# A four-layer transformer block: query and key weights folded once, gate logits by one product of ones, the masked-values product in narrower form

### What does this kernel compute?

```python
# layer 1: cross attention, one head
kp = ctx @ Wk.T; vp = ctx @ Wv.T + bv; qp = norm(x) @ Wq.T + bq
x = x + softmax(qp @ kp.T / sqrt(128)) @ vp @ Wo.T + bo
# layer 2: self attention, 16 heads; its weights are mixed per sequence from 4 experts
h = norm(x)
logits = relu(h.mean(axis=1) @ Wg1 + bg1) @ Wg2 + bg2      # one row of 4 per sequence
weights = softmax over the top 2 of logits, 0 elsewhere
x = x + attention16(h, sum_e weights[e] * W[e]) @ Wo + bo
# layer 3: cross attention, 16 heads, masked keys get the score -60000
x = x + attention16(norm(x), ctx, where(mask == 0, -60000, scores)) @ Wo.T + bo
# layer 4: 8 experts of hidden width 256, top 2 per token
x = x + moe(norm(x))
```

### What does the change do?

Layer 1's scores are (Wq h + bq) . (Wk c), which is (Wk^T Wq h + Wk^T bq) . c. Two products at the start now make Wk^T Wq (`wqk`) and Wk^T bq once, and the scores take the transposed context itself where the projected keys stood; the key product and its eviction are gone, and the weights are stored untransposed for it. In the gate, ScalarE writes the hidden values once per sequence instead of 128 times; GpSimd multiplies them with Wg2 into 16 columns, and one product with a matrix of ones sums them over the partitions and spreads the result. In layer 3 the masked values' product was two products of 128 columns, of which every 16 held 8 values, a one, and 7 empty columns; it is now one product of the 128 value columns and one of a single column of ones, and VectorE forms the 16 denominators with an instruction of its own. `onesf` grows from 64 to 128 columns for the gate.

```diff
@@ GpSimd, cycle @@
+                    if a is not None and k == 11:
+                        gp.wait_ge(g1r_s, at(a, "g1r_s", 1))
+                        nc.gpsimd.tensor_tensor(
+                            g1w[:], g1r[:].rearrange("p (b o) -> p b o", o=1).broadcast_to([P, GROUP, E0]),
+                            ff_g2[:].rearrange("p (o e) -> p o e", o=1).broadcast_to([P, GROUP, E0]),
+                            ALU.mult).then_inc(g1w_s, 1)
                     if x is not None and k == 11:
                         gp.wait_ge(mzs, at(x, "mzs", 1))
@@ ScalarE, start and second_task @@
             act.wait_ge(fold_p, 2)
+            nc.scalar.activation(wqk[:], psX[:, 2 * P:3 * P], ACT.Copy)
             nc.scalar.activation(wvo[:], psX[:, 0:P], ACT.Copy).then_inc(fold_s, 1)
...
-                if a is not None and k == 2:
-                    act.wait_ge(ka_p, at(a, "ka_p", 1))
-                    nc.scalar.activation(ka[:, :, 0:KEYS], four(psA)[:, :, 0:KEYS], ACT.Copy).then_inc(ka_s, 1)
...
                 if a is not None and k == 10:
                     act.wait_ge(g1_p, at(a, "g1_p", 1))
-                    nc.scalar.activation(g1r[:], psA[:, 0:GROUP].rearrange("p (b o) -> p b o", o=1)
-                                         .broadcast_to([P, GROUP, P]), ACT.Relu, bias=ff_bg1[:, 0:1],
+                    nc.scalar.activation(g1r[:], psA[:, 0:GROUP], ACT.Relu, bias=ff_bg1[:, 0:1],
                                          scale=1.0 / TOK).then_inc(g1r_s, 1)
@@ VectorE, start and head_out @@
-            nc.vector.tensor_scalar(qa_b[:], xa_b[:, 0:1], float(P) ** -0.5, None, ALU.mult).then_inc(fold_s, 1)
+            nc.vector.tensor_scalar(qa_b[:], psX[:, 3 * P:3 * P + 1], float(P) ** -0.5, None, ALU.mult).then_inc(fold_s, 1)
...
                 if w == 1:
                     dve.wait_ge(ew_s, at(g, "ew_s", b + 1))
-                    M = psX[:, 2 * P:4 * P].rearrange("p (h w) -> p h w", w=16)
-                    nc.vector.tensor_tensor(mvt[:], M[:, :, 0:DH + 1], ew[:, b, :].rearrange(
-                        "p (h o) -> p h o", o=1).broadcast_to([P, HEADS, DH + 1]), ALU.mult).then_inc(os_s, 1)
+                    M = psX[:, 2 * P:3 * P].rearrange("p (h w) -> p h w", w=DH)
+                    nc.vector.scalar_tensor_tensor(out=osum[:, :, DH], in0=ew[:, b, :], scalar=psX[:, 3 * P:3 * P + 1],
+                                                   in1=O[:, :, DH], op0=ALU.mult, op1=ALU.add)
+                    nc.vector.tensor_tensor(mvt[:], M, ew[:, b, :].rearrange(
+                        "p (h o) -> p h o", o=1).broadcast_to([P, HEADS, DH]), ALU.mult).then_inc(os_s, 1)
                     dve.wait_ge(os_s, at(g, "os_s", 2 * b + 1))
-                    nc.vector.tensor_tensor(osum[:], O[:, :, 0:DH + 1], mvt[:], ALU.add).then_inc(os_s, 1)
+                    nc.vector.tensor_tensor(osum[:, :, 0:DH], O[:, :, 0:DH], mvt[:], ALU.add).then_inc(os_s, 1)
@@ TensorE @@
             mm(psX[:, 0:P], xa_w[:, 2, :], xa_w[:, 3, :]).then_inc(fold_p, 1)
+            mm(psX[:, 2 * P:3 * P], xa_w[:, 0, :], xa_w[:, 1, :])
+            mm(psX[:, 3 * P:3 * P + 1], xa_w[:, 1, :], xa_b[:, 0:1])
             mm(psX[:, P:2 * P], bvrep[:], xa_w[:, 3, :]).then_inc(fold_p, 1)
...
             def masked_v(b):

-                v = vz[1][0:KEYS, b, :, :].rearrange("p (m u) w -> p m (u w)", u=2)
-
-                for u in range(2):
-                    o = psX[:, 2 * P:4 * P].rearrange("p (m u w) -> p m u w", u=2, w=16)[:, :, u, :]
-                    mm(o, mzT[0:KEYS, b, :], v[:, :, u * (VW + 16):u * (VW + 16) + 16])
+                v = vz[1][0:KEYS, b, :, :].rearrange("p (m u) (s r) -> p m (u s) r", u=2, r=16)[:, :, 0:4:3, 0:DH]
+                mm(psX[:, 2 * P:3 * P].rearrange("p (m u r) -> p m u r", u=2, r=DH), mzT[0:KEYS, b, :], v)
+                mm(psX[:, 3 * P:3 * P + 1], mzT[0:KEYS, b, :], onesf[0:KEYS, 0:1])
...
                 if a is not None and k == 3:
-                    pe.wait_ge(ka_s, at(a, "ka_s", 1))
+                    pe.wait_ge(xas, at(a, "xas", 1))
                     for b in range(GROUP):
                         last = mm(psA[0:KEYS, b * P:(b + 1) * P], CT[a % 3][:, b, 0:KEYS], wvo[:])
...
                     for b in range(GROUP):
-                        last = mm(psA[:, b * P:b * P + KEYS], qa[:, b, :], ka[:, b, 0:KEYS])
+                        last = mm(psA[:, b * P:b * P + KEYS], qa[:, b, :], CT[a % 3][:, b, 0:KEYS])
                     last.then_inc(sa_p, 1)
...
                 if a is not None and k == 11:
-                    pe.wait_ge(g1r_s, at(a, "g1r_s", 1))
-                    for b in range(GROUP):
-                        last = mm(psA[:, b * E0:(b + 1) * E0], g1r[:, b, :], ff_g2[:])
-                    last.then_inc(lg_p[0], 1)
+                    pe.wait_ge(g1w_s, at(a, "g1w_s", 1))
+                    mm(psA[:, 0:GROUP * E0], onesf[:], g1w[:].rearrange("p b e -> p (b e)")).then_inc(lg_p[0], 1)
...
-                if a is not None and k == 2:
-                    pe.wait_ge(xas, at(a, "xas", 1))
-                    mm(four(psA)[:, :, 0:KEYS], xa_w[:, 1, :], CT[a % 3][:, :, 0:KEYS]).then_inc(ka_p, 1)
                 if a is not None and k == 3:
                     pe.wait_ge(va_s, at(a, "va_s", 1))
-                    mm(psA[:, :], xa_w[:, 0, :], XA[:].rearrange("p b t -> p (b t)")).then_inc(qa_p, 1)
+                    mm(psA[:, :], wqk[:], XA[:].rearrange("p b t -> p (b t)")).then_inc(qa_p, 1)
@@ lay_out @@
-        "xa_w": T(np.stack([f["L0_xattn_Wq"].T, f["L0_xattn_Wk"].T, f["L0_xattn_Wv"], f["L0_xattn_Wo"].T], 1)),
+        "xa_w": T(np.stack([f["L0_xattn_Wq"], f["L0_xattn_Wk"], f["L0_xattn_Wv"], f["L0_xattn_Wo"].T], 1)),
```

More of the change, by code:

```diff
@@ L165, in build @@
         ones = sb("ones", [P, P], BF16)
-        onesf = sb("onesf", [P, CELLS])
+        onesf = sb("onesf", [P, P])
         cellbase = sb("cellbase", [P, CELLS])
@@ L205, in build @@
         qa = sb("qa", [P, GROUP, P])
-        ka = sb("ka", [P, GROUP, P])
+        wqk = sb("wqk", [P, P])
         va = sb("va", [P, GROUP, P])
@@ L214, in build @@
         pooled = sb("pooled", [P, GROUP])
-        g1r = sb("g1r", [P, GROUP, P])
+        g1r = sb("g1r", [P, GROUP])
+        g1w = sb("g1w", [P, GROUP, E0])
         wc = sb("wc", [P, GROUP, 3 * P])
@@ L248, in build @@
         ew = sb("ew", [P, GROUP, HEADS])
-        mvt = sb("mvt", [P, HEADS, DH + 1])
+        mvt = sb("mvt", [P, HEADS, DH])
         osum = sb("osum", [P, HEADS, DH + 1])
@@ L353, in build @@
         qa_s = sem("qa_s", 1)
-        ka_p = sem("ka_p", 1)
-        ka_s = sem("ka_s", 1)
         va_p = sem("va_p", 1)
@@ L367, in build @@
         g1r_s = sem("g1r_s", 1)
+        g1w_s = sem("g1w_s", 1)
         lg_p = [sem(f"lg_p{i}", 1) for i in range(2)]
```

### What did one profiled run look like?

One profiled execution on the slowest core, in us unless ns is written; L12 is line 12 of the kernel. 1 busy time (PEld: TensorE's weight loads), 2 busy tenths in 40 slices (PEclk: granted clock), 3 DMA queues, 4 the chain that ended last, 5 costly groups with the idle time before them and its releaser, 6 DMA issues.

```text
span 1667.6 us, 35646 instructions
## 1 busy us (share of the span) xinstructions
PE 1461.9 (88%) x11835; PEld 997.9 (60%) x11835; DVE 1159.8 (70%) x3397; ACT 1106.1 (66%) x2975; POOL 692.0 (41%) x1202
## 2 busy tenths in 40 slices
PE   3486899989999999999999999999999774399998
PEld 2254565656565666666565666656565443399997
DVE  1454779898988989898988889888877452033333
ACT  1144787878877878878788778777777351155554
POOL 2113234444453444454544534444443423055555
PEclk9997999999999999999999999989999686699999
DMA  3000000000000000000000000000000004688774
GB/s 80 13 7 13 13 8 13 20 14 20 14 27 11 25 12 26 8 26 14 20 21 13 27 13 26 8 20 2 20 20 8 14 14 153 214 247 238 232 229 130
DMA packets 65813, 84.71 MB, mean 51 GB/s; under 512 B 18251, under 2 KB 35335, under 8 KB 65633
## 3 DMA queue, kind: packets, MB, share of 16 engines
q1 hardware_dynamic: 58720, 69.69, 14.2%
q0 software_dynamic: 6912, 12.75, 2.2%
HBM read 61.95 MB, written 24.10 MB: 52 GB/s over the span
## 4 chain that ended last, share of the span: by engine, by line
PE 61%; ACT 15%; DVE 14%; issue 5%; SPq 3%; POOL 2%; DMA 0%; DVEq 0%; POOLq 0%; ACTq 0%
PE psS L1218 24%; PE psA L1218 14%; PE psT L1455 10%; ACT pt L746 5%; PE psO L1218 4%; PE psX L1218 4%; DVE nm L1066 4%; DVE wc L1149 2%; PE psX L1489 2%; ACT pr L759 1%; PE psX L1246 1%; ACT pa L839 1%; DVE wc L1145 1%; ACT kev L799 1%; ACT pr L755 1%
## 5 line engine op out<-in xcount | busy, mean ns | idle before, releaser
L746 ACT ACTIVATE pt<-psT 128x1024 f32<-128x1024 f32 (+1 forms) x256 | 263.5, 1029 | 207.3 <-PE psT L1455 206.6
L1066 DVE TENSOR_REDUCE nm<-psS 128x4 f32<-128x512 f32 (+1 forms) x512 | 341.5, 667 | 81.4 <-PE psS L1218 78.7
L1218 PE MATMUL psS<-km,qg 32*128 32x512 f32 (+1 forms) x1024 | 297.2, 657 | 7.2 <-DVE sd L1071 7.2
L759 ACT ACTIVATE pr<-psS,nm 128x128 f32<-128x128 f32 (+1 forms) x1024 | 290.1, 381 | 0.0
L1455 PE MATMUL psT<-ident,pr 128*128 128x128 f32 (+1 forms) x2048 | 279.4, 282 | 0.0
L1455 PEld LDWEIGHTS psT<-ident,pr 128*128 128x128 f32 (+1 forms) x2048 | 242.1, 144 | 11.1 <-issue 8.1
L555 POOL TENSOR_TENSOR minus<-zerot,mv 128x1 f32<-128x1 f32 x128 | 34.6, 270 | 471.9 <-DVE mv L928 471.9
L689 POOL DMA_INDIRECT out_x<-res,where x120 | 116.5, 971 | 160.0 <-DVE res L1210 113.5
L755 ACT ACTIVATE pr<-sd 128x512 f32<-128x512 f32 (+1 forms) x256 | 159.4, 623 | 30.6 <-DVE sd L1071 30.5
L1071 DVE TENSOR_TENSOR sd<-psS,nm 128x512 f32<-128x512 f32 (+1 forms) x256 | 172.6, 674 | 8.8
L1218 PE MATMUL psO<-pt,vz 128*32 128x128 f32 (+1 forms) x4096 | 170.2, 285 | 0.3 <-ACT pt L746 0.3
(11 more groups left out here) (225 smaller groups left out, 2698.3 us busy)
## 6 DMA issues: line engine op xcount, KB each, us to landing
we<-in_experts SPq DMA_DIRECT2D x120, 257.0 KB, 3.4
rw<-sorted_rows SPq DMA_DIRECT2D x60, 260.0 KB, 2.8
sorted_rows<-empty SPq DMA_DIRECT2D x29, 260.0 KB, 2.4
X<-in_x SPq DMA_DIRECT2D x16, 256.0 KB, 2.8
ctx_in<-in_ctx SPq DMA_DIRECT2D x16, 240.0 KB, 3.0
msk_in<-in_mask SPq DMA_DIRECT2D x16, 240.0 KB, 2.7
out_x<-res,where POOLq DMA_INDIRECT x120
sorted_rows<-RW,dest POOLq DMA_INDIRECT x64, 2.6
```

Source lines behind the costliest of these rows:

```text
L746: nc.scalar.activation(pt[n % 2][0:nk], psT[0:nk].rearrange("p a (h t) -> p (a h) t", t=P), ACT.Copy).then_inc(pt_s, 1)
L759: last = nc.scalar.activation(pr[n % 2][:, 4 + r, 0:nk], score_bank(w, n, 1)[:, r * P0[w]:r * P0[w] + nk], ACT.Exp, bias=nm[w][:, n // 2, ...
L1066: nc.vector.tensor_reduce(m, src, AX_X, ALU.max, negate=True).then_inc(nm_s, 1)
L1218: return nc.tensor.matmul(out, lhsT, rhs, start=start, stop=stop, **kw)
```

### How long did it take before?

| | |
|---|---|
| time, median of 3 (lowest, highest) | 1666.91 us (1666.75, 1672.57) |
| the profiled execution: its time, its span | 1669.4 us, 1667.6 us |
| busy, share of the span | TensorE 88%, VectorE 70%, ScalarE 66%, GpSimd 41% |
| the chain that ended last | TensorE 61%, ScalarE 15%, VectorE 14%, issue 5%, GpSimd 2% |

### What was expected?

TensorE was taken to set the pace, busy 69.09 of 72.00 us per pipelined cycle. Saving 30 us, less 4 for VectorE's chain, 3 for GpSimd and a few for VectorE's load, left about 21 us: 1646 us, range 1634 to 1659.

### What happened to the run time?

Faster: a run takes 1.2% less time than it did.

The changed kernel takes 1648.01 us (median of 4; 1645.89 to 1654.99) against 1667.68 us before (median of 4): a ratio of 0.9884, 95% interval 0.9848 to 0.9919. That is 19.7 us less, in the forecast direction and within the stated range. The profiled execution took 1648.25 us, its span 1646.2 us, where the one before took 1669.4 us.

The account below looks back on a forecast made before the run.

Parts of the forecast that it names:

- 1.9 us of its work out of each of 16 groups: TensorE per group: key product 1.07, gate passes 0.70, masked values up to 0.2 us; 30 us in sixteen groups.
- about 9 us back as waits: Given back from 30 us: 4 us behind VectorE's longer chain, 3 us for GpSimd's product, a few for VectorE's load.
- three quarters: Share of the run that fifteen or so pipelined cycles of 72.00 us were taken to make up.
- its last and smallest term: Pipelined cycles: some saving turns into waits for VectorE, which has 10 us of slack per cycle; "a few" us.
- The sum of 21 us: Whole kernel: 30 - 4 - 3 - a few leaves about 21 us saved, 1646 us.
- 0.2 us of wait per group: Gate: GpSimd's product queues behind its normalisation step and comes nearly in time; perhaps 0.2 us per group, 3 us.
- 0.70 us per group: Gate: eight TensorE passes of 0.95 us together become two of some 0.25 us.
- 1.07 us for each of 16 groups: Layer 1: the key product's TensorE time goes once per group, with a 0.61 us ScalarE eviction and the wait between.
- at most 3 us less of TensorE: Masked-values product: four passes per sequence stay, weight loads set their time; at most 0.05 us from narrower data.
- some 4 us of waits: VectorE's extra instruction, 0.2 us net per sequence ahead of the reciprocal, delays TensorE on each of 21 waits.
- The prediction's way to the other side: GpSimd a microsecond late per group, 64 longer VectorE chains holding TensorE 0.3 us each: eats 35 us, gives 1672 us.

### Why was the prediction right, and what its sum had wrong?

**The main cause.** The kernel went from 1667.68 to 1648.01 us, 0.9884 of before. In the profiled executions the pipelined cycles of the first three layers, one per group of four sequences, ended 23.7 us earlier. Of these, 11.5 us came off in three cycles in which the kernel before had a VectorE instruction of 0.2 to 0.4 us held for another 2.4 us while GpSimd masked keys: they took 238.5 us together before and 227.0 us after. The narrower masked-values product with its longer VectorE chain moved VectorE's work against GpSimd's so that these holds went away; added to the gate part alone, it shortened the three cycles by 8.9 us and all cycles by 8.6 us. With the gate alone they had gone from 238.5 to 236.0 us already, nearly all of it in the third, where the granted clock was 0.94 before and 0.98 with the gate. Another 6.6 us came off before the pipeline was full, 3.1 us while it drained, and 2.5 us in the ten other full cycles.

**The mechanism of the prediction: right in the filling and draining, wrong in the full cycles.** The prediction had TensorE set the pace, took 1.9 us of its work out of each of 16 groups (30 us), and gave about 9 us back as waits. The work did go: TensorE's busy time fell by 33.3 us. The cycles take up 83% of the span before (1384.81 of 1667.6 us), where three quarters had been read, and a full one 75.67 us. But in a full cycle at the upper clock TensorE was busy 72.21 us before and 70.57 us after, and the cycle went from 75.67 to 75.56 us. So of 1.64 us saved 1.53 us came back as waits, where the prediction's sum has about 0.6 us per group. The step that failed is its last and smallest term, "a few" us of waits because VectorE had 10 us of slack per cycle. That slack was read from busy time. What the runs showed in its place: with one VectorE instruction held 2.4 us longer a cycle took 78.3 instead of 75.7 us, so VectorE's work had next to no slack. In the whole kernel TensorE's share of the chain that ended last went from 61% to 46% and VectorE's from 14% to 26%. Which instructions make up the 75.5 us was not traced.

**The forecast time was met in part by luck.** The sum of 21 us lost more to waits than it allowed and won 11.5 us that it doesn't contain. With the key product folded and the new gate, but the old masked product, the three holds stay and the kernel took 0.9930 of before, 11.7 us less. In the profiled executions the stage behind the cycles took 2.3 us longer after the change (282.8 to 285.1 us), which is why less than 23.7 us reached the end; why was not looked into.

**The waits.** In 500 to 1100 us TensorE's waits for the score buffers (`sd`) and the head output (`att`) of VectorE and for ScalarE's exponential of layer 1 (`pa`) rose from 5.7 us to 17.8 us. Those for `pa` and the score buffers came with the fold (alone: 3.0 to 6.3 us and 2.7 to 4.8 us), the one for the head output with the gate (alone 4.5 us). They are not the masked part's doing: with the fold and the gate but the old masked product they stand at nearly the same size, 6.3, 5.7 and 4.5 us.

**GpSimd's product in the gate: right, but the passes it saved were worth little.** The prediction allowed 0.2 us of wait per group; TensorE waited for it once, 0.6 us. GpSimd finished at 698.76 and TensorE came at 699.08. The six passes were priced at 0.70 us per group; with the gate alone a full cycle took 75.68 us against 75.67.

**The fold, mis-sized.** The prediction let 1.07 us for each of 16 groups, 17 us, pass nearly whole. The run with the fold alone shortened the cycles by 13.6 us, a full one by 0.20 us, and its median lies 9 to 11 us under that of before on the same chip. On top of masked values and gate the fold shortened the cycles by 8.0 us (1369.12 to 1361.15). TensorE had waited for ScalarE's eviction of 0.61 us that went with it three times, 1.8 us in all.

**The masked-values part: no wash.** The prediction had at most 3 us less of TensorE (0.05 us per sequence, from eight passes over four columns read as long as those over 128, though its rows give 0.12 and 0.18 us for one) against some 4 us of waits for VectorE's extra instruction. Neither number holds. The passes hold TensorE 0.47 instead of 0.55 us per sequence, 5.2 us in all, and as full cycles with and without them are equally long (75.72 and 75.68 us beside the gate) these brought nothing there. VectorE's extra instruction costs less than its 0.24 us: the chain from its first instruction to `att` went from 0.96 to 1.07 us, and TensorE's waits behind that chain were 12.8 us with fold and gate and 14.9 us with the masked part besides. What the part brought is the end of the three holds: 8.6 us on top of the gate and 7.6 us on top of fold and gate (1368.71 to 1361.15).

**What the prediction did not see at all.** The masked values alone made the kernel 1.7% slower, 1.0169 (1.0131 to 1.0208). The longer chain put VectorE's gate arithmetic later against GpSimd, so that a sum of 0.22 us (`rk`, two SBUF inputs) took 2.63 us while GpSimd masked keys, in 11 of the 16 groups: 11 x 2.41 = 26.5 us more. TensorE's waits for the score buffers rose from 2.7 to 16.6 us in 500 to 1100 us. The cycles ended 26.1 us later. That the two numbers are so near is chance: of other instructions held that long there was one instead of three, and the clock was lower (0.94 against 0.99 from 600 to 1000 us), which also lengthened cycles. Putting that masking a slot later brought `rk` back to 225 ns, but then it met the mixing of weights (mean 796 instead of 686 ns) and the kernel took 1.0108. With the gate part beside it, whose 0.22 us product on GpSimd comes ahead of scatter and masking, `rk` led the masking by 0.69 instead of 0.60 us, its mean was 274 ns and the kernel took 0.9907. So the masked part is a gain in the whole change only because the gate part happens to keep the two apart. The prediction's way to the other side named late GpSimd and long VectorE chains, but priced them at 0.3 us each and not as a lock on one instruction. That 0.09 us of lead is what decides follows from the timelines: in all eight kernels the instructions of the gate and the mixing that began 0.59 to 0.66 us ahead of the first of two maskings were held (25 of them), and no `rk` with a lead of 0.68 to 0.90 us was. The lead was not varied by itself. Why the kernel before had its holds in just three cycles was not looked into.

### What carries over to other kernels?

Measure the length of an undisturbed cycle before and after, and not only the busy share: an engine that was busy 95% of it lost 1.64 us of work, and the cycle got 0.11 us shorter. Compare the cycles of one kernel with each other too. Three of thirteen were 2.7 to 5.3 us longer than the rest, and what they hid was worth half of this change's gain.

Before moving work between VectorE and GpSimd, look in the timeline for VectorE instructions on SBUF shortly ahead of a long GpSimd one: a shift of 0.1 us there cost more than all that the change saved. A held instruction counts as busy, so compare its duration with that of the same shape elsewhere; the page's busy time of VectorE (1186.9 against 1160.5 us for the same instructions) gives the collision away. Judge parts of a change in combination as well as alone, since here one part was worth +26.1 us alone and -8.6 us beside another.

### What did the hardware show that was not expected?

- A VectorE instruction can be held by a GpSimd one that the trace has begin later. `rk` began at 719.82 and should have ended at 720.04; the masking is recorded from 720.42, and `rk` ended at 722.45. In all eight kernels the gate's small comparisons and sum (`gt`, `eq`, `rk` over 64 columns, 0.21 to 0.22 us by themselves) were held when they began 0.59 to 0.66 us ahead of the maskings, and `rk` was not when it began 0.68 to 0.90 us ahead. Whether GpSimd takes the ports before its recorded start, or its spans are that rough, stays open.
- Narrow passes save little where each has its weights loaded anew. From the second pass on, the eight gate passes over 4 columns began 0.11 us apart (712.487 to 713.157), as the four masked ones over 128 columns did (711.027 to 711.251); with two of these cut to one column, the four took 0.47 instead of 0.55 us. The Trainium skill ("TensorE: Matmul & The Clock Gate", section "LDWEIGHTS (loading the stationary operand)") gives a weight load the columns divided by 1.2 in ns, an estimate of 107 ns for 128 columns. The loads here began 0.11 us apart, which agrees, but each is recorded with 0.19 us.
- In the run with the held sums the granted clock was 0.94 from 600 to 1000 us against 0.99 before, with TensorE busy 373.5 of 400 us against 383.1. The fall to 0.53 from 725 to 735 us came behind a held `rk` and TensorE's wait of 1.55 us, and the kernel before had its 10 us at 0.50 behind a hold as well. So the waits seem to cost clock besides, which no run separated; with the whole change (375.4 of 400 us busy) it stayed at 0.99.
